# Sampling the last slice of an image in both halves of the TensorE array

## What was changed

The last slice is now sampled in both halves. The upper half takes patches 0 to 8, the lower half patches 9 to 16, in three groups in place of six. For this the patch of the last slice is loaded into both halves of the partitions, the weights of its taps are built for both halves (`weights`, one more product for each of two ky), and VectorE copies the lower half's values in three copies beside ScalarE's three. The semaphores of the two copies now count alike, 51 an image.

```diff
@@ -148,7 +148,11 @@
 
         def patches_loaded(b, t):
 
-            return 288 * b + min(64 * (t // 2 + 1), 288) if t % 2 == 0 else 256 * b + 64 * (t // 2 + 1)
+            return (320 if t % 2 == 0 else 256) * b + 64 * (t // 2 + 1)
+
+        def sampled(b, t):
+
+            return PRIME + 51 * b + min(6 * t + 6, 51)
 
         def all_images(eng, step):
             with eng.Fori(0, B - 2) as b:
@@ -195,11 +199,12 @@
                 for c in range(max(t - 1, 0), min(t, NCH - 1) + 1):
                     sp.wait_ge(s_xs[c % 4], PRIME + 16 * (2 * b + c // 4 + 1))
                 sp.sem_inc(s_pass_sp, 1)
-                for h in range(1 if t == TILES - 1 else 2):
+                for h in range(2):
+                    at = 8 * t if t == TILES - 1 else 8 * t + 4 * h
                     for d in range(2):
                         dst = patch[t % 2][64 * h + d:64 * h + 64:2, 1 - d:NPATCH - d, :]
                         sp.dma_start(dst.rearrange("p j c -> p (j c)"),
-                                     xnt[8 * t + 4 * h:8 * t + 4 * h + 8].rearrange("w r k c -> (w r) (k c)")).then_inc(s_patch[t % 2], 16)
+                                     xnt[at:at + 8].rearrange("w r k c -> (w r) (k c)")).then_inc(s_patch[t % 2], 16)
 
             def store_turned(n, c):
 
@@ -216,7 +221,7 @@
                 sp.dma_start(xraw[:], x[bass.ds(n, 1), :, :].rearrange("a c p -> c (a p)")).then_inc(s_x, 16)
 
             def step(b, t, prep, ahead):
-                sp.wait_ge(s_smp, PRIME + 54 * b + 6 * t + 6)
+                sp.wait_ge(s_smp, sampled(b, t))
                 sp.sem_inc(s_pass_sp, 1)
                 if t < 7:
                     load_patch(b, t + 2)
@@ -293,9 +298,9 @@
 
                 k0 = 3 if t == TILES - 1 else 0
                 act.wait_ge(s_conv, PRIME + NCH * b + max(t - 1, 0))
-                for g in range(GROUPS):
+                for g in range(3 if t == TILES - 1 else GROUPS):
                     n = min(12, PC - 12 * g)
-                    act.wait_ge(s_smp, PRIME + 54 * b + 6 * t + g + 1)
+                    act.wait_ge(s_smp, PRIME + 51 * b + 6 * t + g + 1)
                     act.activation(val[t % 2][:, k0:, 0:4, 12 * g:12 * g + n],
                                    v_ps[0][g % 2][:, 0:432].rearrange("p (k r c) -> p k r c", r=4, c=12)[:, k0:, :, 0:n], ACT.Identity).then_inc(s_v0, 1)
 
@@ -357,7 +362,7 @@
 
             def step(b, t, prep, ahead):
                 upper_values(b, t)
-                act.wait_ge(s_smp, PRIME + 54 * b + 6 * t + 6)
+                act.wait_ge(s_smp, sampled(b, t))
                 if prep and t == 0:
                     first_step(b)
                 elif prep and t == NCH:
@@ -436,9 +441,17 @@
 
             def lower_values(b, t):
                 dve.wait_ge(s_conv, PRIME + NCH * b + max(t - 1, 0))
+                if t == TILES - 1:
+                    for g in range(3):
+                        at = 12 * g + 36
+                        n = min(12, PC - at)
+                        dve.wait_ge(s_smp, PRIME + 51 * b + 6 * t + g + 1)
+                        dve.tensor_copy(val[t % 2][:, 3:, 0:4, at:at + n],
+                                        v_ps[1][g % 2][:, 0:432].rearrange("p (k r c) -> p k r c", r=4, c=12)[:, 3:, :, 0:n]).then_inc(s_v1, 1)
+                    return
                 for g in range(GROUPS):
                     n = min(12, PC - 12 * g)
-                    dve.wait_ge(s_smp, PRIME + 54 * b + 6 * t + g + 1)
+                    dve.wait_ge(s_smp, PRIME + 51 * b + 6 * t + g + 1)
                     dve.tensor_copy(val[t % 2][:, :, 4:8, 12 * g:12 * g + n],
                                     v_ps[1][g % 2][:, 0:432].rearrange("p (k r c) -> p k r c", r=4, c=12)[:, :, :, 0:n]).then_inc(s_v1, 1)
 
@@ -490,12 +503,12 @@
                         product(i, ky, 0, 0, ky, 2)
                     ins = product(i, ky, 2 - ky, 1, 0, 2)
                 if i > 0 and ky > 0:
-                    ins = product(i - 1, ky, 4 - ky, 0, 0, ky)
+                    for h in range(2 if i == NCH else 1):
+                        ins = product(i - 1, ky, 4 - ky, h, 0, ky)
                 ins.then_inc(s_out[ky], 1)
 
             def step(b, t, prep, ahead):
-                if t < NCH:
-                    lower_values(b, t)
+                lower_values(b, t)
                 if ahead and t == NCH:
                     moments(b + 2)
                 if ahead and 4 <= t < NCH:
@@ -578,22 +591,24 @@
                 pe.wait_ge(s_patch[t % 2], PRIME + patches_loaded(b, t))
                 last = t == TILES - 1
                 k0 = 12 if last else 0
-                for j in range(NPATCH):
-                    g, slot = j // 3, j % 3
+                for i in range(9 if last else NPATCH):
+                    g, slot = i // 3, i % 3
                     if slot == 0:
                         if g == 1 and mapped:
                             pe.wait_ge(s_cp, PRIME + 4 * (2 * b + 2 + t))
                             pe.wait_ge(s_sig, PRIME + 4 * (2 * b + 2 + t))
-                        pe.wait_ge(s_v0, PRIME + 54 * b + 6 * t + g - 1)
-                        if not last:
-                            pe.wait_ge(s_v1, PRIME + 48 * b + 6 * t + g - 1)
+                        pe.wait_ge(s_v0, PRIME + 51 * b + max(6 * t + g - 1, 0))
+                        pe.wait_ge(s_v1, PRIME + 51 * b + max(6 * t + g - 1, 0))
                         pe.sem_inc(s_pass_pe, 1)
-                    for h in range(1 if last else 2):
+                    for h in range(2):
+                        j = i + 9 * h if last else i
+                        if j == NPATCH:
+                            continue
                         for d in range(DG):
                             out = v_ps[h][g % 2][CG * d:CG * (d + 1), 0:432].rearrange("p (r c) -> p r c", c=12)
                             ins = pe.matmul(out[:, k0:, 4 * slot:4 * slot + 4], patch[t % 2][64 * h:64 * h + 64, j, CG * d:CG * (d + 1)],
                                             samp[64 * h:64 * h + 64, d, k0:, 4 * j:4 * j + 4], start=True, stop=True)
-                    if slot == 2 or j == NPATCH - 1:
+                    if slot == 2 or i == NPATCH - 1:
                         ins.then_inc(s_smp, 1)
 
             def maps_tap(n, q, k):
@@ -654,8 +669,8 @@
                 cols = slice(2 * (k % 3), 2 * (k % 3) + W)
                 if k == 0:
                     pe.wait_ge(s_band, PRIME + NCH * b + m)
-                    pe.wait_ge(s_v0, PRIME + 54 * b + 6 * m + 12)
-                    pe.wait_ge(s_v1, PRIME + 48 * b + 6 * m + 6)
+                    pe.wait_ge(s_v0, PRIME + 51 * b + min(6 * m + 12, 51))
+                    pe.wait_ge(s_v1, PRIME + 51 * b + (51 if m == NCH - 1 else 6 * m + 6))
                 if k < 3:
                     ins = pe.matmul(out, wcv[:, k, :], val[i][:, k, :, cols], start=(k == 0), stop=False)
                 else:
@@ -675,8 +690,8 @@
                 pe.matmul(x_ps[:, 1:2], group[:], gs[:, 2:3], start=True, stop=True).then_inc(s_pg, 1)
 
             def sampled_copied(b, t):
-                pe.wait_ge(s_v0, PRIME + 54 * b + 6 * t + 6)
-                pe.wait_ge(s_v1, PRIME + 48 * b + min(6 * t + 6, 48))
+                pe.wait_ge(s_v0, sampled(b, t))
+                pe.wait_ge(s_v1, sampled(b, t))
                 pe.sem_inc(s_pass_pe, 1)
 
             def first_step(b):
```

## The program it belongs to

```python
# layer 0: x = x + deform(_gn(x))
om   = grouped_conv(x, offset_w, groups=2, dilation=2) + offset_b   # 54 maps: 36 offsets, 18 masks
mask = sigmoid(om[:, 36:]) * 2
py   = off[..., 0, :, :] + (ky * 2 + grid_y)                        # 9 taps, 2 channel groups
px   = off[..., 1, :, :] + (kx * 2 + grid_x)
val  = bilinear_gather(xg, py, px) * mask                           # zero outside the image
out  = einsum('bgckhw,ogck->bohw', val, w)
# layer 1: x = x + irfft2(mix(rfft2(_gn(x)), w1, w2))               # 2 x 32 x 32 modes
```

## The kernel as it stood

| | |
|---|---|
| time, median of 3 runs | 2293.56 us (2291.0 to 2296.76) |
| the profiled execution | 2294.17 us, span 2292.4 us |
| TensorE matmul busy | 2066.2 us (90%) |
| VectorE busy | 1335.7 us (58%) |
| ScalarE busy | 922.5 us (40%) |
| DMA, main queue | 55.1% of 16 engines |
| sampling matmuls (line 594) | 9248 records, 346.7 us |
| granted TensorE clock | 0.985 of full speed |

### One profiled run, no edit

The page is one execution under the profiler, slowest core; times in us unless marked ns, Lnnn a source line. Parts: engine busy times, 40 slices in busy tenths (PEclk is TensorE's granted clock), DMA queues, the critical chain, the costliest instruction groups (busy, mean ns, idle before and its releaser), DMA issues. The chain is left out here.

```text
span 2292.4 us, 67603 instructions
## 1 busy us (share of the span) xinstructions
PE 2066.2 (90%) x28293; PEld 1614.4 (70%) x28293; DVE 1335.7 (58%) x2000; ACT 922.5 (40%) x1765; POOL 120.2 (5%) x98
## 2 busy tenths in 40 slices
PE   5799999999999999999999999897787777877788
PEld 2577677677677677677677676886676666666688
DVE  4686586586586586587586672574434344333434
ACT  2454454454454454454554443541222222222243
POOL 3100100100100010010110000000000000000000
PEclk9899999999999999999999999899989999999999
DMA  5153253253253253253243331639999999999988
GB/s 176 48 148 93 67 147 93 66 148 93 69 145 93 65 148 94 64 147 97 70 108 93 75 95 55 258 136 418 414 401 408 413 416 414 418 402 413 414 338 330
DMA packets 112645, 463.68 MB, mean 202 GB/s; under 512 B 12784, under 2 KB 46832, under 8 KB 63728
## 3 DMA queue, kind: packets, MB, share of 16 engines
q1 hardware_dynamic: 110064, 442.66, 55.1%
q0 software_dynamic: 2304, 16.78, 1.8%
HBM read 408.79 MB, written 50.59 MB: 200 GB/s over the span
## 5 line engine op out<-in xcount | busy, mean ns | idle before, releaser
L329 ACT ACTIVATE samp<-turn_ps 128x512 f32<-128x512 f32 x624 | 350.5, 597 | 252.0 <-PE turn_ps L647 251.7
L475 DVE TENSOR_TENSOR outer<-rowh,near 128x768 f32<-128x768 f32 (+1 forms) x448 | 354.5, 851 | 158.0 <-PE turn_ps L647 157.9
L647 PEld LDWEIGHTS turn_ps<-table_ident,outer 128*128 128x128 f32 x2496 | 289.4, 142 | 154.3 <-issue 93.2
L1273 PE MATMUL l_ps<-pool,xin 128*16 128x128 f32 x8192 | 273.4, 278 | 137.3 <-DMA pool<-wspec 111.8
L594 PE MATMUL v_ps<-samp,patch 64*64 64x144 f32 x9248 | 346.7, 286 | 26.7 <-DVE val L442 11.3
L299 ACT ACTIVATE val<-v_ps 128x432 f32<-128x432 f32 (+2 forms) x432 | 212.7, 499 | 375.2 <-PE v_ps L594 370.9
L594 PEld LDWEIGHTS v_ps<-samp,patch 64*64 64x64 f32 x9248 | 289.1, 133 | 89.2 <-issue 85.7
L647 PE MATMUL turn_ps<-table_ident,outer 128*128 128x128 f32 x2496 | 347.2, 276 | 0.9 <-ACT samp L329 0.7
L1273 PEld LDWEIGHTS l_ps<-pool,xin 128*16 128x16 f32 x8192 | 209.1, 98 | 187.4 <-DMA pool<-wspec 121.3
L442 DVE COPY val<-v_ps 128x432 f32<-128x432 f32 (+1 forms) x384 | 218.9, 581 | 104.4 <-PE v_ps L594 88.6
L663 PE MATMUL conv_ps<-val,wcv 128*128 128x384 f32 (+1 forms) x768 | 270.4, 433 | 0.0
(11 more groups left out here) (102 smaller groups left out, 2057.4 us busy)
## 6 DMA issues: line engine op xcount, KB each, us to landing
pool<-wspec SPq DMA_DIRECT2D x256, 1024.0 KB, 8.7
patch<-xn_scratch SPq DMA_DIRECT2D x272, 256.0 KB, 4.6
band<-x SPq DMA_DIRECT2D x64, 256.0 KB, 2.7
xn_scratch<-stage SPq DMA_DIRECT2D x64, 256.0 KB, 4.7
x_scratch<-band SPq DMA_DIRECT2D x64, 256.0 KB, 4.9
xin<-x_scratch SPq DMA_DIRECT2D x15, 1024.0 KB, 7.6
xraw<-x SPq DMA_DIRECT2D x7, 2048.0 KB, 8.5
pool<-x_scratch SPq DMA_DIRECT2D x12, 1024.0 KB, 8.7
```

The source lines that it names most:

```text
L329: act.activation(samp[:, :, 4 * k:4 * k + 4, 2 * (k % 3):2 * (k % 3) + W], turn_ps[bank(i, k)][:].rearrange("p (g r c) -> p g r c", g=DG, ...
L475: return dve.tensor_tensor(dst, rows[:, :, :, None].to_broadcast([128, n, WIN, WIN]), cols[:, :, None, :].to_broadcast([128, n, WIN, WIN]) ...
L647: ins = pe.transpose(turn_ps[bank(i, k)][:, 256 * g + 128 * j:256 * g + 128 * j + 128], src, ident[:])
L1273: ins = pe.matmul(m_ps[n % 2][32 * j:32 * j + 2 * B, q * C:(q + 1) * C], xs[n % 2][:, k, (1 - r) * B:(3 - r) * B], wt[:, k % (NB // 2), r, :],
```

## Expected

TensorE was taken to bound the sampling stretch. About 1.45 us saved in the last slice, less some 0.1 us of waiting, gave 1.35 us an image, 10.8 us for eight: 2283 us, range 2278 to 2289.

## On the chip

Run time went down by 1.0%.

The time fell from 2293.56 us to 2271.33 us (2268.93 to 2273.7), by 22.2 us: ratio 0.9898, interval [0.9881, 0.9915].

A forecast was written before the change was run, and what follows sets the result against it.

The forecast's parts named there:

- the stretch: Sampling on TensorE: its rows follow almost without a gap, VectorE and ScalarE mostly wait; the last slice takes 3.66 us.
- The last slice's own term: Last-slice sampling on TensorE: from 3.66 us to about 2.2 us, saving 1.35 us an image after some 0.1 us lost.
- a hand-over loop of copies and matmuls: Last slice before: two value buffers and ScalarE's copy pairs 1.31 us apart, not the array's pace, set the 3.66 us.
- the third group: Last slice after: 20 records waiting for VectorE's first copy, starting near 1.6 us and ending near 2.2 us.
- off the path: Added work beside TensorE's path: two products under 2 x 0.96 us on VectorE; patch loads with over a step to land.
- The rival with its 2306 us: Last slice: VectorE, with 0.75 us to spare, gates there and costs 1.5 us an image; slower was given 0.05.

## Afterwards

### Why the prediction was too small

The main cause of the gain of 22.2 us (2293.56 to 2271.33 us) is double. Sampling the last slice in both halves makes it 1.58 us shorter (3.66 to 2.08 us), which is worth 12.6 us in eight images. Counting the two kinds of copies alike makes TensorE compute one wait value instead of two in each sampling group of the six looped images, and that is worth most of the rest: the steps of these images that sample slices 1 to 7, whose sampling matmuls and copies are untouched, took 5.75 us less (720.71 to 714.96 us in sum). With the halves but two separate values the kernel took 2282.81 us, 10.2 us less than before beside it; with one value but the last slice still in one half it took 2286.13 us, 6.8 us less. The two ratios, 0.9943 and 0.9958, multiply to 0.9901; the whole change measured 0.9898.

**The step that failed: the sum had one term.** The prediction, 2283 us with a range of 2278 to 2289 us, counted 1.35 us an image for the last slice, 10.8 us in all, and put the new counters (51 an image for both, in place of 54 and 48) at nothing, without a word. They were the missing term. It is shown three ways: full slices, whose matmuls and copies are untouched, fell from 5.05 to 4.93 us in the looped images; they went back to 5.05 us when the values were set apart by a constant; and they stayed at 5.00 us in image 7, where waits compare with constants and no value is computed. With the single value alone the six looped images took 9.07 us less and image 7 the same. The gain is counted in hand-overs: TensorE waits for copies about twice in a full slice, and each time it starts 0.06 us sooner.

**Why so small an instruction is on the path.** TensorE was said to bound the stretch, and that held; within it, a sampling group cannot start before the copies of the group two before are done. In the kernel before, the second of the two register instructions also carried the wait for ScalarE's copies. So it could not run ahead: it started when the copy had ended, the wait for VectorE's copies stood behind it, and the matmuls behind that. From the end of VectorE's copy to the first matmul it took 0.16 us before and with the values set apart, 0.10 us after and with the single value alone (medians of the looped images); in the written-out images it took 0.10 us in all of them. The rhythm of VectorE's copies shows the same: from the first copy of a pair to the first of the next it took 1.79 us before (469.20 to 470.99 us) and 1.73 us after (462.20 to 463.93 us). The register instruction alone lasts 0.03 us; in every run it came and went together with the split of the two waits over two instructions, so what each of them costs is not shown. It was missed because register instructions are not counted as busy, and the timeline draws the 136 matmuls of a slice as one run without a gap. The Trainium skill, "Advanced Engine Details and Errata", section "Sequencer Loop", says that the sequencer executes control instructions itself and that other engine instructions can be queued meanwhile. By that one might hope that the cost is hidden; here, where the register instruction had itself to wait for a copy, it was not.

**The last slice's own term was sized well, by a partly wrong reason.** 2.2 us were forecast and 2.08 us measured. In image 7, where only this term acts, the saving was 1.47 us, against the 1.35 us forecast. But the prediction said that the 3.66 us were a hand-over loop of copies and matmuls and not the array's pace. With the last slice still in one half but in four wide groups it took 3.18 us, and records came 0.0415 us apart, so 2.8 us of the 3.66 us were pace; waits on copies were some 0.5 us. In both halves the starts of single records give 0.021 us a record, 1.4 us for 68: the second half of the array saved about 1.4 us, and the fewer hand-overs some 0.2 us. The misreading did little harm to the size: the old length was measured, and the new one was added up along the path that the rows show, with the third group behind VectorE's first copy. That group was forecast to start 1.6 us into the slice; it started after 1.48 us with the values apart (396.57 to 398.05 us). "TensorEngine Tiling (Array Packing)" of the Trainium skill gives up to twice the speed where a dimension, here the contracted one, is at most 64 (section "Theoretical Speedup"); the records agree (0.0415 to 0.021 us). Its section "PSUM Bottleneck" warns that the copies out of PSUM may become the bottleneck after a fourfold speed-up, and advises to use ScalarE and VectorE for them; here, at twice the speed and with both engines copying, the third group of the kernel with the halves and separate values did wait 0.25 us on VectorE's copy.

**What was said to be off the path was off it.** The two further products were to fit into the 3.38 us in which VectorE waits before a band addition; that wait shrank to 2.52 us, a wait of 1.57 us ahead of it to 1.11 us, and the 0.75 us ahead of the last slice did not change. The rival with its 2306 us, VectorE gating the last slice with copies and products, did not come about.

**What stays open.** Full slices of the written-out images take 5.00 us, longer than the 4.93 us of the looped ones with one register value, though no value is computed there. Most of that lies before the first copies: in the kernel after they start 1.04 us into a full slice of image 3 (461.16 to 462.20 us) and 1.09 us into one of image 7 (1170.57 to 1171.66 us). Nothing was run on why. Nor was the first step of an image explained, where each of the two parts alone gains (1.8 and 3.4 us over six images) and both together gain 2.6 us.

### What to carry to other kernels

Where a loop variable enters the values of two waits that stand together, look whether the values differ. In this kernel different values cost one more register instruction and a second waiting instruction at each sampling group, and 0.06 us at each hand-over that TensorE waited for. Give semaphores that are waited for together the same count per round and the same offset, so that one value serves them. When a diff renumbers semaphores, list the register instructions that come and go, give them a term of their own in the sum, and compare the looped with the written-out part of the trace. Here the idle half of the array was worth using on a short slice, with the copies split over two engines as well.

### What was not expected of the hardware

A second register value for two waits that stand together cost 0.06 us at each hand-over that TensorE waited for (0.16 against 0.10 us from copy to matmul), in a stretch where TensorE's rows show no gap. With the single value alone the six looped images took 9.07 us less, for 49 register instructions fewer an image; that is 0.03 us for each (9.07 / 6 / 49), as an average over those that were on the path and those that were not. Such instructions appear in no busy row. The total of executed instructions on the page tells of them (67603 before, 67602 with the values apart, 67310 with the shared value alone, 67295 after), and the trace lists them by source line, each 0.03 us long.
